# Plain passes of a graph network: four of 416 quads of tiles a pass fetched row by row by SyncE, and in two passes four more by ScalarE

### What does this kernel compute?

```python
def conv(h, W, b):                       # third layer, twice
    h = h @ W
    agg = jax.ops.segment_sum(h[src] * norm[:, None], dst, num_segments=n)
    return agg + b
...
msg_sum = jax.ops.segment_sum(hn[src], dst, num_segments=n)     # fourth layer
```

### What was edited?

Quads 101, 202, 303 and 404 are no longer gathered by POOL. SP fetches them, with one DMA for each of a quad's 512 rows. In the passes without `act_program` (the first two), ACT does the same with quads 105, 206, 307 and 408. Each of the two engines has one buffer of four tiles (`single_rows`: in `st6` for SP, in `wk` behind the zeros for ACT) and one of indices (`index_lists`, in `ald`).

For a quad the engine loads its 512 source numbers as four rows of 128 (`index_in`), then for each tile reads eight numbers at a time into registers and issues eight DMAs of one row each, which raise `fetched[n][m]`. From the second quad on it first waits until PE has summed the one before, which frees the buffer. SP does `last_load` after the third quad, and the wait for `loading` at the end. PE waits for `fetched` in place of `gathered` and takes the rows from the other buffer. POOL's waits are as they were; its loop over tiles is empty for those quads.

```diff
+        BY_SP, BY_ACT = (101, 202, 303, 404), (105, 206, 307, 408)
+        index_lists = [ald[0:QUAD, n * P:(n + 1) * P].bitcast(I32) for n in range(2)]
+        single_rows = [st6[:, 0:QUAD * P], wk[:, 34 * P:38 * P]]
+
+        def fetch_rows(eng, engine, table, quads, n, between=None):
+
+            for m, g in enumerate(quads):
+                if m > 0:
+                    eng.wait_ge(summed.sem, summed.after(quads[m - 1] + 1))
+                eng.dma_start(index_lists[n], t["src"][g * QUAD * P:(g + 1) * QUAD * P].rearrange("(u e) -> u e", e=P))\
+                    .then_inc(index_in[n].sem, 16)
+                eng.wait_ge(index_in[n].sem, index_in[n].after(16 * (m + 1)))
+                for u in range(QUAD):
+                    for e0 in range(0, P, HALF):
+                        at_row = nc.values_load_multi_w_load_instructions(
+                            index_lists[n][u:u + 1, e0:e0 + HALF], engines=[engine], min_val=0, max_val=N,
+                            skip_runtime_bounds_check_because="src holds node numbers")[1]
+                        for e in range(HALF):
+                            eng.dma_start(single_rows[n][e0 + e:e0 + e + 1, u * P:(u + 1) * P], table[bass.ds(at_row[e], 1), 0:D])\
+                                .then_inc(fetched[n][m].sem, 16)
+                if between is not None and m == 2:
+                    between(eng)
...
+            singles = [BY_SP, () if act_program is not None else BY_ACT]
+            gathers_in = lambda g: 0 if any(g in quads for quads in singles) else tiles_of(g)
...
-                    if last_load is not None:
-                        last_load(sp)
+                    fetch_rows(sp, mybir.EngineType.SP, table, singles[0], 0, last_load)
...
-                        for u in range(tiles_of(g)):
+                        for u in range(gathers_in(g)):
                             k = g * QUAD + u
                             pool.indirect_dma_start(gbuf[g % 4 * QUAD + u], None, table, bass.IndirectOffsetOnAxis(srcT[:, edges_of(k)], 0))\
...
+                        if gathers_in(g):
+                            pe.wait_ge(gathered[g % 4].sem, gathered[g % 4].after(gathered_upto(g)))
+                        for n, quads in enumerate(singles):
+                            if g in quads:
+                                m = quads.index(g)
+                                pe.wait_ge(fetched[n][m].sem, fetched[n][m].after(16 * QUAD * P))
+                                rows = [tile_of(single_rows[n], u) for u in range(QUAD)]
...
+                else:
+                    @block.scalar
+                    def _(act):
+                        fetch_rows(act, mybir.EngineType.Activation, table, singles[1], 1)
```

More of the change, by code:

```diff
@@ L202, in build @@
         order_in = sig("order_in")
+        index_in = [sig(f"index_in{n}") for n in range(2)]
+        fetched = [[sig(f"fetched{n}_{m}") for m in range(4)] for n in range(2)]
         weights_in, rows_read, starts_ready, sent_back, tile_heads, ends_in_rows, own_counts = (
@@ L668, in aggregate @@
             tiles_of = lambda g: min(QUAD, KE - g * QUAD)
+            singles = [BY_SP, () if act_program is not None else BY_ACT]
+            gathers_in = lambda g: 0 if any(g in quads for quads in singles) else tiles_of(g)
+            gathered_upto = lambda g: 16 * sum(gathers_in(h) for h in range(g % 4, g + 1, 4))
             zeros = wk[0:1, 4 * HALF * P:4 * HALF * P + W4 // 2].bitcast(BF16)
@@ L702, in _ @@
                         pe.matmul(bank(g % NBK), zeros[:, 0:P], zeros, start=True, stop=False, skip_group_check=True)
-                        pe.wait_ge(gathered[g % 4].sem, gathered[g % 4].after(g // 4 * 16 * QUAD + 16 * tiles_of(g)))
                         rows = gbuf[g % 4 * QUAD:(g % 4 + 1) * QUAD]
+                        if gathers_in(g):
[5 more added lines that the diff above has]
+                                rows = [tile_of(single_rows[n], u) for u in range(QUAD)]
                         if g % 2 == 0:
@@ L745, in aggregate @@
             for a, s in enumerate(gathered[0:4]):
-                s.passed(16 * sum(tiles_of(g) for g in range(a, NQD, 4)))
+                s.passed(16 * sum(gathers_in(g) for g in range(a, NQD, 4)))
+            for n, quads in enumerate(singles):
+                index_in[n].passed(16 * len(quads))
+                for m in range(len(quads)):
+                    fetched[n][m].passed(16 * QUAD * P)
             summed.passed(NQD)
```

### Where does the old version spend its time?

One profiled execution on the slowest core, in us unless ns is written; L12 is line 12 of the kernel. 1 busy time (PEld: TensorE's weight loads), 2 busy tenths in 40 slices (PEclk: granted clock), 3 DMA queues, 4 the chain that ended last, 5 costly groups with the idle time before them and its releaser, 6 DMA issues. The chain is left out here.

```text
span 15914.7 us, 135785 instructions
## 1 busy us (share of the span) xinstructions
PE 7548.0 (47%) x37264; PEld 5957.4 (37%) x37264; DVE 6564.5 (41%) x14422; ACT 1623.9 (10%) x4027; POOL 11512.2 (72%) x12099
## 2 busy tenths in 40 slices
PE   2333333333334344337777755555555555355555
PEld 2322222222222122127777743333343333234444
DVE  5555553555555433335555542222332222422222
ACT  4000000000001100013333310000000000100000
POOL 6777775777775777777777757777667777477776
PEclk5666665666665555569999975555555555555555
DMA  4333222222221111124444442222122222122222
GB/s 137 76 74 74 70 62 64 54 54 54 54 53 34 23 31 30 26 47 107 107 107 107 107 78 53 53 53 68 48 63 53 53 53 53 49 53 53 53 53 64
DMA packets 1255355, 995.98 MB, mean 63 GB/s; under 512 B 700923, under 2 KB 1076008, under 8 KB 1252798
## 3 DMA queue, kind: packets, MB, share of 16 engines
q0 software_dynamic: 386880, 691.09, 18.4%
q1 hardware_dynamic: 644838, 273.68, 6.7%
q10 hardware_dynamic: 222904, 22.53, 1.1%
HBM read 867.45 MB, written 132.36 MB: 63 GB/s over the span
## 5 line engine op out<-in xcount | busy, mean ns | idle before, releaser
L687 POOL DMA_INDIRECT wk<-tab,srcT x4983 | 4707.9, 945 | 1695.6 <-issue 1517.0
L711 PE MATMUL PS<-wk 128*128 128x128 f32 x9966 | 2564.0, 438 | 2930.2 <-DMA wk<-tab,srcT 2930.2
L786 POOL DMA_INDIRECT hs<-tab_g,srcT x3322 | 3149.8, 948 | 1019.4 <-issue 1000.6
L711 PEld LDWEIGHTS PS<-wk 128*128 128x128 f32 x9966 | 2198.8, 325 | 3554.5 <-DMA wk<-tab,srcT 3552.3
L740 DVE TENSOR_TENSOR F<-F,PS 128x512 f32 x1248 | 859.2, 688 | 4613.4 <-PE PS L711 4613.4
L2008 POOL DMA_INDIRECT wk<-tab,hs x1776 | 1680.8, 946 | 579.2 <-issue 538.4
L1930 POOL DMA_INDIRECT rec_d<-hs x1661 | 1610.9, 970 | 540.7 <-issue 505.3
L940 PE MATMUL PS<-wk,hs 128*128 128x128 f32 x6656 | 1265.5, 368 | 685.4 <-DVE hs L973 656.0
L940 PEld LDWEIGHTS PS<-wk,hs 128*128 128x128 f32 x6656 | 1178.2, 274 | 774.4 <-issue 720.4
L988 DVE TENSOR_TENSOR F<-F,PS 128x126 f32 x3328 | 951.3, 286 | 662.4 <-ACT hs L875 193.6
L1917 PE MATMUL PS<-hs 128*128 128x448 bf16 x416 | 224.4, 539 | 1284.6 <-DVE hs L1801 1281.6
(11 more groups left out here) (422 smaller groups left out, 9815.5 us busy)
## 6 DMA issues: line engine op xcount, KB each, us to landing
hs<-tab_b SPq DMA_DIRECT2D x1776, 56.0 KB
wk<-tab,srcT POOLq DMA_INDIRECT x4983, 2.5
hs<-tab_g,srcT POOLq DMA_INDIRECT x3322
wk<-tab,hs POOLq DMA_INDIRECT x1776
rec_d<-hs POOLq DMA_INDIRECT x1661, 2.1
rec_d<-wk SPq DMA_DIRECT2D x37, 432.0 KB
hs<-rec_d SPq DMA_DIRECT2D x444, 36.0 KB
hs<-attr_d ACTq DMA_DIRECT2D x208, 64.0 KB
```

The source lines that it names most:

```text
L687: pool.indirect_dma_start(gbuf[g % 4 * QUAD + u], None, table, bass.IndirectOffsetOnAxis(srcT[:, edges_of(k)], 0))\
L711: last = pe.matmul(to, rows[u], onehot[j], start=False, stop=u == tiles_of(g) - 1, skip_group_check=True)
L786: pool.indirect_dma_start(gt[n % 2][:, j, :], None, table, bass.IndirectOffsetOnAxis(srcT[:, n * BT + j:n * BT + j + 1], 0)).then_inc(half ...
```

### What were the times without the change?

| | |
|---|---|
| median of 3 runs | 15904.27 us (15904.11 to 15907.04) |
| profiled execution | 15916.47 us |
| its span | 15914.7 us |
| first gather of the three passes | 9403.3, 11569.1, 13798.4 us |
| last gather of each | 11481.8, 13643.2, 15872.6 us |
| gathers a pass | 1661 |
| POOL busy, whole span | 11512.2 us (72%) |

### Faster or slower?

Faster: a run takes 0.64% less time than it did.

The changed kernel takes **15801.8 us** (median of 4 runs, 15799.1 to 15806.1) against 15904.2 us before (4 runs): ratio 0.9936, 95% interval 0.9924 to 0.9948, or 102.4 us less. The forecast was 15814.

A forecast was written before the change was run, and what follows sets the result against it. POOL's gathers were taken to bound the passes. Savings of 35.0 + 40.0 + 20.0 less 5.1 for traffic gave 89.9 us, so 15814 us against 15904.3; 15,800 to 15,880 should hold 8 in 10.

The forecast's parts named there:

- the forecast's own: Range of the main case, chance 0.71: 15,802 us (100 us gained, nothing lost) to 15,835.
- POOL's gathers are the pass: In the three passes POOL never waits but at the broadcast; a gather costs 1.2494 us, a quad 4.998 us.
- An ordinary skip is gained in full: A skipped quad away from the broadcast makes POOL wait for no sum, so its whole 5.0 us is saved.
- 1.45 us of cover: At POOL's wait after a skip: POOL arrives 6.25 us after a gather whose quad is summed after 4.8 us.
- Quad 303 is lost: First pass, at the broadcast: POOL stands until 303 is summed anyway, so that skip's 5.0 us are lost.
- The rows come in time: SP's and ACT's fetches take 299 us each with 495 us available, so they are hidden with 196 us to spare.
- The rival's mechanism: Two row queues hinder each other, rows take over 0.88 us and POOL waits; about 16,235 us at 1.0 us a row, chance 0.13.
- over 200 rows a us: Argument against late rows: SP's window DMAs, 112 rows each, already moved that many at full pace over all DMA engines.
- POOL's lead of 6 us: In the late-rows rival, POOL is ahead by 6 us of a 60 us delay, so it stands 54 us at each of four places.
- The traffic's price: Row DMAs slow POOL's gathers by 1.8 ns each over some 2840 gathers, costing 5.1 us.
- Everything outside the three passes stays: Only the gathers of the three passes were counted; all time outside them was taken as unchanged.

The follow-up runs named there:

- the kernel with 14 skips a pass: Changed kernel with seven quads per queue a pass (six in the first), 12, 14 and 7 skips, also called more quads: 15736.1 us, ratio 0.9896 to the kernel before.
- the kernel with every 50th quad alone: Changed kernel with SP alone fetching eight quads a pass, 50 apart, and the broadcast after the last: 16377.2 us, ratio 1.0302 to the kernel before.
- the last experiment: Changed kernel without fetches, skipping only quad 101 in pass 1, 404 and 408 in pass 2, 412 in pass 3: 15882.8 us against 15908.8 before.

### Why was the prediction right?

The time came out 12.4 us under the forecast, inside the wide range (15,800 to 15,880) and at the lower edge of the forecast's own, which began at 15,802 and by its own sum should have begun at 15,804. The main mechanism held, POOL's gathers and the one lost skip. Two small terms were off, the traffic by 5.1 us and the ends of the passes by 8.7, both the same way.

**POOL's gathers are the pass.** Shown: without the fetches the skips alone give the whole gain within what can be told, and the gain follows the number of skips, 56, 39, 102 and 166 us for 12, 8, 20 and 33 quads.

**An ordinary skip is gained in full.** Shown: in the second pass POOL has no idle time but issue in spite of eight skips; it had 1.45 us of cover by the forecast. The limit showed in the kernel with 14 skips a pass, where two skips lay two quads apart and POOL waited 1.5 us.

**Quad 303 is lost.** Shown twice in the traces: by the wait of 9.63 us, and by moving the quad.

**The rows come in time.** Right with room, and each part was off: a row takes 0.41 us (SP) or 0.39 (ACT), not 0.50, since the issue itself took 225 and 235 ns where the window loads had 317; a load of eight values takes 0.78 and 0.83 us, not 0.6. The two misses work against each other, and a fetch is 266 or 273 us and not 299. With 196 us to spare neither mattered. The rival's mechanism, two queues that hinder each other, did not show: SP's fetch takes 266 to 267 us beside ACT's, in the third pass without it, and in the kernel with every 50th quad alone; ACT's takes 273 beside SP's and 272 alone. The trace also shows why there is room: each queue's packets take 0.4% of the time of 16 engines. Even if all rows of both went through one engine, that engine would be busy for 16 x 0.8 = 13%; which engine carried them no run shows. Two details of the rival were wrong. Its "over 200 rows a us" counts the fifth DMA of a step as a window; the four windows are 4 x 112 / 2.80 = 160. And it takes POOL's lead of 6 us off at each of the four places, where the run with every 50th quad shows that only the first late quad profits from it.

The Trainium skill (DMA: Bandwidth & Descriptors, section "Latency and other measured facts") has about 0.8 us for the smallest HBM round trip, and the prediction's estimates by that page took rows strictly one by one: 453 us for a fetch of one queue, 862 for two that share an engine. The measurement differs and decides: 266 and 273 us side by side, loads included. As the time of a single round trip the figure is not contradicted, since the last row has landed at most 1.2 to 1.5 us after its issue began; it does not set the distance from one small DMA to the next.

**The traffic's price was mis-sized.** 5.1 us were forecast from L2008's 1.8 ns; measured it is under 1 us (943.6 ns with and without, and 0.3 to 0.4 ns more in the gap while both queues issue). L2008's DMAs moved 112 rows each, at a DMA share of 0.59 in the burst, where the share is 0.22 beside the row DMAs (9396 to 9600). That this is the reason was not tried.

**The ends of the passes were not in the sum.** "Everything outside the three passes stays" failed for them: from the last gather to the barrier they took 9.30 us three times, and 5.65, 5.55 and 7.99 after, 8.7 us less in all. So the sum is 95 us from the gathers and 8.7 from the ends, 104, against 102.4 measured; 89.9 were forecast. No row or reason of the prediction spoke of the ends: this part of the gain is luck.

### What carries over to other kernels?

Here one engine's issue was the bound and each of its steps cost the same. A step that an idle queue took over was then worth its full period, but only where the bound engine did not wait anyway: look for its few waits first, put no step next to them, and leave enough steps between two that are taken away.

Work that an idle queue does ahead of time is hidden as long as it fits into its window. Beyond that the bound engine's lead helps once, at the first late place; from then on the whole shortfall is paid each time. With 272 us of need, distances of 58 and 59 quads gained 166 us and one of 50 lost 475.

Price a new form of instruction by the row nearest in shape, here the one of a single run (262 ns, against 225 measured and 317 for the windows), and judge the window with both bounds. And let the range of a sum have room for what starts when the counted work ends.

### What did the runs show of the hardware?

**Many one-row DMAs are cheap beside indirect gathers.** SP and ACT together issued 3.8 one-row DMAs a microsecond (378 in 100 us, loads of addresses included) for 266 us at a time. None took over 0.55 us to issue in the changed kernel, and the mean gather on POOL stayed 943.6 ns. The two queues' packets took 0.8% of the time of the 16 DMA engines.

**A register load of eight values is not one price.** 591 ns on PE in the passes, 781 on SP and 827 on ACT in the fetches; four values on SP took 300. Loads are 50 of a fetch's 266 us. What makes SP's and ACT's slower was not tried.

**The end of a block on POOL changes with the gathers that were left out.** The second pass before, from the last gather, then the changed kernel's, then that of the last experiment; the stage that follows starts when the barrier is passed:

```profile
13643.16 0.94 POOL L687 DMA_INDIRECT wk<-tab,srcT  x1 [0.30 <-issue]
...
13652.70 1.09 DVE L2219 TENSOR_TENSOR F<-F,hs 128x896 f32<-128x896 f32 x1 [4.08 <-PEq L670]
```
```profile
13552.95 0.94 POOL L714 DMA_INDIRECT wk<-tab,srcT  x1 [0.30 <-issue]
...
13558.74 1.09 DVE L2260 TENSOR_TENSOR F<-F,hs 128x896 f32<-128x896 f32 x1 [0.32 <-PEq L698]
```
```profile
13618.33 0.94 POOL L715 DMA_INDIRECT wk<-tab,srcT  x1 [0.30 <-issue]
...
13627.21 2.09 DVE L2255 TENSOR_TENSOR F<-F,hs 128x896 f32<-128x896 f32 x2 [3.38 <-PEq L698]
```

DVE idles 4.08, 0.32 and 3.38 us before the next stage, though its own last addition always ends some 5.5 us after the last gather. From the last gather to POOL's release of the barrier the trace has:

| gathers in the pass | us to the release | where |
|---|---|---|
| 1661 | 9.30 | before, and fetches without skips |
| 1657 | 8.98, 8.97 | last experiment, passes 1 and 3 |
| 1653 | 8.64 | its pass 2 |
| 1645 | 7.99 | SP alone; the changed kernel's pass 3 |
| 1633 | 7.01 | more quads, pass 3 |
| 1629 | 6.69 | every 50th quad, all passes |

That is 0.33 us for each quad not gathered. Passes that also skip ACT's quads don't lie on the line: 1645 with ACT's four alone had 8.65, 1629 with both lists 5.5 to 5.7 (right behind DVE's last addition), 1613 and 1605 in the first two passes of the kernel with more quads 6.36 and 6.03. So the number alone does not set it. What POOL does in that time has no record, and why the lists differ stays open.
